# A recurrent step in which GpSimd's full state waits for DVE's next input

### Which function is being tuned?

```python
def cell(h, x):
    gi = x @ W_ih + b_ih
    gh = h @ W_hh + b_hh
    i_r, i_z, i_n = jnp.split(gi, 3, axis=-1)
    h_r, h_z, h_n = jnp.split(gh, 3, axis=-1)
    r = jax.nn.sigmoid(i_r + h_r)
    z = jax.nn.sigmoid(i_z + h_z)
    n = jnp.tanh(i_n + r * h_n)
    h_new = (1.0 - z) * n + z * h
    return (h_new, h_new)
...
swish = jax.nn.silu(_linear_bit(x, w1, g1))
x_v = _linear_bit(x, w2, g2)
h = swish * x_v
return _linear_bit(h, w3, g3)          # added to x
```

### What was edited?

GpSimd's `whole_state(t)` gets one more wait: for `flat_done`, which DVE counts up when it has made `change_flat` of step t + 1. It is waited for where 3 <= t + 1 < 40, that is in all passes but the last; in the last pass, and in the loop that runs only if the states have not settled, it is as before. No instruction of arithmetic is added, removed or changed.

```diff
-            def whole_state(t):
+            def whole_state(t, behind):
 
                 pool.wait_ge(new_done, t + 1)
                 pool.wait_ge(old_done, t + 1)
+                if behind:
+
+                    pool.wait_ge(flat_done, main_count.inputs(t + 1))
                 pool.tensor_tensor(hcur[:, t % 2, :], share_new[:, t % 2, :], share_old[:, :], ALU.add)\
                     .then_inc(h_full, 1)
...
-                whole_state(t)
+                whole_state(t, BLIND <= t + 1 < LAST)
...
-                            whole_state(s)
+                            whole_state(s, False)
```

### What did one profiled run look like?

How to read it: one execution, slowest core, us unless ns; L and a number is a source line. 1 busy time by engine, 2 the same in 40 slices (tenths; PEclk the granted TensorE clock), 3 DMA queues, 4 the chain that set the end, 5 groups by cost and what they waited for, 6 DMA issues and landing times.

```text
span 251.0 us, 7979 instructions; the slowest of 8 cores (245.8 to 251.0 us)
## 1 busy us (share of the span) xinstructions
PE 171.6 (68%) x3232; PEld 115.6 (46%) x3232; DVE 169.1 (67%) x476; ACT 148.1 (59%) x397; POOL 104.9 (42%) x222
## 2 busy tenths in 40 slices
PE   0099987695687887776776677685347617976790
PEld 0034334344466665665655566574336414333250
DVE  0004376788668887887878888658656764889941
ACT  2003655477677777876567787446677744768710
POOL 0001123444244435555555555346883811566200
PEclk9999999999999999999999999799997775999798
DMA  5999999200000255310004547100000000000011
GB/s 121 302 336 328 347 332 232 93 4 0 4 3 3 97 201 206 99 81 3 3 9 166 170 170 206 51 3 3 1 3 1 3 0 0 0 0 5 0 42 50
DMA packets 6586, 23.06 MB, mean 92 GB/s; under 512 B 512, under 2 KB 1416, under 8 KB 5392
## 3 DMA queue, kind: packets, MB, share of 16 engines
q1 hardware_dynamic: 6080, 22.15, 27.3%
q10 hardware_dynamic: 464, 0.35, 0.6%
HBM read 21.98 MB, written 0.52 MB: 90 GB/s over the span
## 4 chain that ended last, share of the span: by engine, by line
DVE 28%; POOL 20%; PE 20%; issue 15%; ACT 9%; DMA 4%; POOLq 0%; DVEq 0%; SPq 0%; ACTq 0%
PE banks L628 5%; PE banks L586 5%; DMA stage<-w_ih 4%; DVE change_flat L1071 4%; POOL room_a L425 4%; POOL share_old L415 4%; PE banks L695 4%; DVE change_hi L1075 3%; POOL hcur L432 3%; DVE share_new L1056 3%; POOL base L442 2%; DVE banks L1048 2%; DVE banks L1043 2%; DVE whh_lo L1118 2%; DVE inner L1048 2%
## 5 line engine op out<-in xcount | busy, mean ns | idle before, releaser
L628 PE MATMUL banks<-whh_hi,change_hi 128*32 128x256 f16 x752 | 30.2, 281 | 46.3 <-DVE change_hi L1075 44.8
L628 PEld LDWEIGHTS banks<-whh_hi,change_hi 128*32 128x32 f16 x752 | 16.1, 97 | 58.9 <-DVE change_hi L1075 56.6
L415 POOL TENSOR_TENSOR share_old<-update,hcur 128x128 f32<-128x128 f32 x45 | 20.8, 462 | 52.0 <-ACT update L850 49.7
L586 PE MATMUL banks<-stage 128*32 128x384 f32 x320 | 30.2, 517 | 12.5 <-DMA stage<-w_ih 12.5
L848 ACT ACTIVATE reset<-banks 128x128 f32<-128x128 f32 x47 | 12.9, 276 | 42.5 <-PE banks L628 42.5
L975 ACT ACTIVATE raw<-raw,at 128x512 f32<-128x512 f32 x48 | 31.7, 710 | 0.0
L432 POOL TENSOR_TENSOR hcur<-share_new,share_old 128x128 f32<-128x128 f32 x50 | 24.3, 486 | 15.8 <-DVE share_new L1056 14.8
L968 ACT ACTIVATE scr<-raw 128x512 f32<-128x512 f32 x38 | 23.3, 618 | 0.0
L586 PEld LDWEIGHTS banks<-stage 128*32 128x32 f32 x320 | 11.0, 115 | 26.1 <-issue 25.0
L611 PE MATMUL banks<-gates,identf 128*128 128x256 f32 x60 | 22.5, 459 | 0.0
L1131 DVE TENSOR_SCALAR stage<-raw 128x512 bf16<-128x512 f32 x48 | 21.2, 442 | 0.0
(11 more groups left out here) (163 smaller groups left out, 370.7 us busy)
## 6 DMA issues: line engine op xcount, KB each, us to landing
raw<-w SPq DMA_DIRECT2D x12, 1024.0 KB, 6.5
stage<-w_ih SPq DMA_DIRECT2D x4, 768.0 KB, 13.9
stage<-w_hh SPq DMA_DIRECT2D x3, 768.0 KB, 18.7
gains<-g SPq DMA_DIRECT2D x1, 1024.0 KB, 27.5
stage<-w_hh SPq DMA_DIRECT2D x2, 384.0 KB, 20.4
stage<-x_t SPq DMA_DIRECT2D x1, 640.0 KB, 7.8
gains<-g SPq DMA_DIRECT2D x2, 256.0 KB, 26.4
stage<-x_res SPq DMA_DIRECT2D x1, 512.0 KB, 9.8
```

The source lines that it names most:

```text
L415: pool.tensor_tensor(share_old[:, :], update, before, ALU.mult).then_inc(old_done, 1)
L586: return pe.matmul(x_home(i)[tile(j), P:], xT[:, k, tile(place(i))], wih[:, k, j, :], start=(k == 0), stop=(k == KC - 1), skip_group_check ...
L628: last = pe.matmul(all_sums(t)[tile(j), HN:UPDATE, :], state[:, tile(k)], w[:, k, j, 0:2 * P], start=False, stop=False, skip_group_check=True)
```

### What were the times without the change?

| | before |
|---|---|
| median of 3 executions | 253.24 us (253.18 to 253.61) |
| profiled execution | 252.9 us, span 251.0 us |
| PE busy | 171.6 us (68%) |
| DVE busy | 169.1 us (67%) |
| ACT busy | 148.1 us (59%) |
| GpSimd (POOL) busy | 104.9 us (42%) |
| chain that ended last | DVE 28%, POOL 20%, PE 20%, issue 15%, ACT 9%, DMA 4% |
| `hcur` on GpSimd, L432 | x50, 24.3 us, mean 486 ns |
| `change_flat` from `old_less` on DVE, L1071 | x27, 14.5 us, mean 538 ns |
| transposition `change_hi`, L1075 | x47, 14.6 us, mean 311 ns |

### What was expected?

In the third and fourth passes one dependent chain through DVE, the transposition, TensorE's products and ScalarE's sigmoid and tanh sets the step length. Sum: 253.24 - 4.2 + 0.2 = 249.2 us, range 247.8 to 251.2.

### What happened to the run time?

Run time went down by 1.1%.

| | before | after |
|---|---|---|
| median of 9 executions each | 253.18 us (251.24 to 253.87) | 250.13 us (248.93 to 251.36) |
| ratio | | 0.9889, 95% interval 0.9854 to 0.9925 |
| profiled execution | 252.9 us, span 251.0 us | 249.29 us, span 247.4 us |
| mean span of the eight cores in it | 249.1 us | 245.1 us |

The changed kernel is faster by 1.1%, some 3 us. The instructions are the same; what differs is when they run. The added lines move the later ones down by three: L1074 is what was L1071, L1078 was L1075, L435 was L432.

The account below looks back on a forecast made before the run.

Parts of the forecast that it names:

- an operation of the chain held up by GpSimd's addition: Third and fourth passes, 18 steps: DVE's next input runs behind GpSimd's full-state addition; moving that addition behind it saves 4.2 us.
- two forms of the same 128x128 operation: DVE's next input: median 576 ns over 18 steps behind GpSimd's addition, 292 ns in steps where it is not behind.
- both engines are released by the same new share: Third and fourth passes: one new share releases DVE and GpSimd, whose addition starts 0.08 us ahead of DVE's next input.
- a term that was chosen, not worked out: Excess taken off the chain in 18 steps: 5.1 us by the median, 3.3 us by the shortest; 4.2 us taken.
- steps in which other work ends the wait: In 11 steps DVE's 0.67 us reduction ends just as the candidate's product begins; gain reduced by 0.2 us.
- the coarse steps gain nothing: Coarse and base steps already have the 292 ns next input, so the added wait gains nothing there.

### Why was the prediction right?

The prediction said 249.2 us, within 247.8 to 251.2 us, faster. The kernel took 250.13 us against 253.18 us, ratio 0.9889 (0.9854 to 0.9925). The mechanism that it named, an operation of the chain held up by GpSimd's addition, is what the runs show. Three of its steps were off, one of them in its sum, and that the sum came so near is in part luck.

**The main cause.** In the two change passes GpSimd's addition of the full state (`hcur`) had begun just before DVE's next input (`change_flat`). The next input, which everything waits for, then took 576 ns (median of 18), and 292 ns once GpSimd waited for it. With the wait in these 18 steps alone the kernel had the same ratio, 0.9891 (0.9846 to 0.9936); with the wait everywhere but in them it had none of the gain, 1.0018 (0.9995 to 1.004). A plain change step on core 0 went from 3.32 to 3.03 us, which is the 0.29 us that the one operation got shorter.

**That it comes from the clash of the two engines.** The prediction took it from two forms of the same 128x128 operation, one where GpSimd had begun ahead (0.01 to 0.13 us in the 18 steps of all eight cores) and one of 292 ns where it had not. It holds: with no wait at all, but GpSimd's addition begun a little later by a 0.15 us memset, DVE's operation took 293 ns and the addition 0.53 us, and the ratio was 0.9886 (0.9847 to 0.9925). The operands are not the reason: the 292 ns form of the changed kernel reads the same ones. And in the last pass of the changed kernel, which has no wait, the next input still took 0.47 to 0.59 us in all 9 such steps. A stretched `change_flat` ended 0.60 us after the addition's start, 0.15 us after its end, whether it had begun 0.01 or 0.13 us after that start. That is one engine waiting for the other, not two of them sharing. The Trainium skill, page "SBUF — State Buffer", section "Summary: rules for kernel authors", states that where a DVE instruction has two inputs in SBUF and a GpSimd instruction reads SBUF, the second one to issue is blocked until the first finishes. By that rule, the traces agree that it is the second one that ends late; but the held-up operation ended 0.15 us after the other and not a full 0.29 us after it, and the start in the records did not always tell which was second. When a memset on DVE stood ahead of the next input in 9 steps of the base pass, the next input began 0.03 us (128x64 memset) or 0.10 us (128x128) behind the addition in 8 of them and was not held up, and the base pass grew by 0.4 and 1.0 us only, where the one step in which the next input was held up (t = 17) was 0.35 and 0.28 us longer by itself.

**What puts GpSimd ahead: a step that missed.** The prediction said that both engines are released by the same new share (`share_new`). That is so in the coarse and base steps, where DVE begins first. These are rows of the kernel before, a base step and then a change step:

```profile
71.68 0.29 DVE L1056 TENSOR_TENSOR share_new<-banks,keep_new 128x128 f32<-128x128 f32 x1 [0.33 <-ACT banks L856]
72.01 0.29 DVE L1071 TENSOR_TENSOR change_flat<-share_new,share_old 128x128 f16<-128x128 f32 x1
72.05 0.56 POOL L432 TENSOR_TENSOR hcur<-share_new,share_old 128x128 f32<-128x128 f32 x1 [0.61 <-DVE share_new L1056]
...
139.36 0.52 POOL L425 TENSOR_TENSOR room_a<-share_old,base 128x128 f32<-128x128 f32 x1
139.52 0.29 DVE L1056 TENSOR_TENSOR share_new<-banks,keep_new 128x128 f32<-128x128 f32 x1
```

In the base step the next input begins 0.03 us and the addition 0.08 us after the share is done. In the change step the next input also needs `old_less` (`room_a`), which GpSimd makes, and that ended last, at 139.88 us; the addition began at 139.89 us and the next input at 139.97 us. In all 18 steps on all eight cores the next input began 0.09 us after the end of `old_less`. So GpSimd is ahead in the change steps because DVE is released later there, by GpSimd's own work.

**The sum: a term that was chosen, not worked out.** The prediction multiplied the median excess by 18 (5.1 us) and the shortest by 18 (3.3 us) and took 4.2 us between them without a reason for that point. The excess of the 18 operations over 292 ns, added up one by one, is 4.7 us in the kernel before. On core 0, which had no stall of TensorE, the stretch of the change passes went from 67.63 to 63.38 us, 4.25 us. The rest, 0.4 us, was lost in two steps (t = 21 and 35) in which ScalarE's work on the weights stands right ahead of the sigmoid. This is the first of them, the transposition, that work and the sigmoid, before and after:

```profile
97.84 0.31 DVE L1075 STREAM_TRANSPOSE change_hi<-change_flat 128x128 f16<-128x128 f16 x1
97.94 1.32 ACT L975 ACTIVATE raw<-raw,at 128x512 f32<-128x512 f32 x2
99.16 0.26 ACT L848 ACTIVATE reset<-banks 128x128 f32<-128x128 f32 x1
...
97.83 0.31 DVE L1078 STREAM_TRANSPOSE change_hi<-change_flat 128x128 f16<-128x128 f16 x1
98.10 1.32 ACT L978 ACTIVATE raw<-raw,at 128x512 f32<-128x512 f32 x2
99.33 0.26 ACT L851 ACTIVATE reset<-banks 128x128 f32<-128x128 f32 x1
```

The sigmoid began 1.50 us after the transposition's start instead of 1.32 us, and the step took 3.48 us instead of 3.58 us, a gain of 0.10 us where the operation had got shorter by 0.28 us. So the prediction was right to take something off for steps in which other work ends the wait, and wrong about the work and the size: it took off 0.2 us for DVE's 0.67 us reduction, which ends just as the candidate's product begins. There are ten of these reductions and not eleven, and they still took 0.67 us and cost nothing.

**What else may run beside GpSimd.** Beside GpSimd's moved additions the reduction took 0.67 us, the copy out of PSUM 0.52 us and the transposition 0.31 us, as before. The same page of the Trainium skill, section "Who interferes with whom", says that a DVE instruction with at most one input in SBUF, outside the modes that use both ports, does not contend with GpSimd; these three rows agree. A scaling of weights from 128x512 f32 to bf16, with one input, did get longer beside GpSimd's update of the base, from 0.41 to 0.58 us in six steps; it still ended 0.09 us before DVE's next operation began.

**The coarse steps: a step that missed.** The prediction said that the coarse steps gain nothing and left it there. They lose: GpSimd's addition, moved behind the next input, now runs beside DVE's split of the recurrent weights, which reads two operands from SBUF. Two such splits took 1.57 us instead of 1.37 us, and three steps of the coarse stage with two splits each went from 3.25 to 3.35 us, 0.3 us in all. With the wait only in the 18 change steps these three are back at 3.25 us.

**Why the median moved by 3.05 us and not by 4.** In the profiled pair the mean span of the eight cores fell by 4.0 us (249.1 to 245.1 us), but that pair overstates it. Over the timed executions the mean of the cores was 248.3 us (25 executions) and 249.0 us (13 executions, another chip) in the kernel before and 245.0 us (9 executions) in the changed one, which is 3.2 to 3.9 us less. That fits the 4.25 us less the 0.3 us of the coarse steps and less a longer stall of TensorE in step 38, which waits for nothing that the trace shows; this is the row of it on core 5 of the changed kernel, in the timeline:

```profile
154.04 0.51 PE L631 MATMUL banks<-whh_hi,change_hi 128*32 128x256 f16 x12 [0.67 <-DVE change_hi L1078]
155.77 0.40 PE L631 MATMUL banks<-whh_hi,change_hi 128*32 128x256 f16 x4 [1.21 <-issue]
```

The group of 16 products stops after the twelfth for 1.21 us; on core 0 it does not stop at all. The extra length of step 38, averaged over the cores of a profiled execution, was 0.63, 0.52, 0.50 and 0.65 us in four kernels with the long change steps and 0.90, 1.06 and 0.94 us in three with the short ones, so 0.4 us came back this way. The last load of weights stands nearer to it in the kernels with short steps: the transfer behind it is issued 6.3 us ahead of step 38 and no longer 7.2 us. Whether the load makes the stall was not tried.

The time, though, is that of the slowest core, and the cores differ more in the kernels with short steps: over their timed executions the slowest core was 2.8 to 3.6 us above the mean of the cores in these three kernels, against 2.1 to 2.4 us in the four others. Why is left open.

### What carries over to other kernels?

Where two engines work on after the same event, look in the timeline at which of them begins first and at the duration of the same operation with and without the other beside it. The differences there, added up step by step and not by their median, are the most that an order by one semaphore (or a slightly later start) is worth; then look for steps in which a third engine's work ends the wait, because they gain less. Ask too what releases each of the two: here the operation of the chain was second only where it needed one more operand. Put first the one that the chain needs, and move the other under work that does not clash with it: in this kernel a transposition, a copy out of PSUM and a reduction took no harm; an operation with two SBUF operands and a scaling from f32 to bf16 did, and the scaling had room for it. The last pass of this kernel still has the long form: over the 9 steps its excess over 292 ns adds up to 1.9 us on a core. What a wait there would be worth was not tried. And when a chain gets shorter on every core, expect less of it in the time of the slowest one.

### What did the runs show of the hardware that was not expected?

- The engine that comes second pays, and the price differs by engine: DVE's 292 ns operation became 576 ns (median), GpSimd's 454 ns addition became 530 to 600 ns. In the coarse and base steps, coming first by 0.04 us was enough.
- A busy engine can be a waiting one: DVE's busy time fell by 2.3 us and GpSimd's by 1.3 us with the same instructions. DVE's `change_flat` alone fell by 4.7 us, and 2.2 us came back in operations that GpSimd now held up.
- The starts in the records are not sharp enough to predict the winner. With a 128x128 memset ahead of it, `change_flat` began 0.10 us behind GpSimd's addition and still took 0.23 us, while 0.01 us behind, without a memset, it had been the one to wait.
- TensorE stopped in the middle of a group of 16 products for up to 1.6 us, at the same instruction of step 38, in most cores and not in others.
